# Ordering expert tiles by batch and weaving attention and routing between the tiles of two expert stages

## What was changed

A table of candidates, one per partition (expert, tile of the expert), is ranked with small matmuls after batches 3, 4 and 5 (first stage) or 3 to 7 (second stage), so that tiles that are full by then come first in the list; 13 and 21 tiles are listed early. From this order follows after how many tiles a batch's results are complete (`done_after`). All loops over tiles are unrolled, and `weave` emits half steps of both expert stages with the pieces of each batch's attention and routing between them. The gate and up products of a tile have one PSUM bank each instead of two; the result of the down projection and the transposed input share a bank. Loads in flight are up to 8 instead of 6. The bias of the projection is added by GpSimd into `XB` instead of by a matmul, and the exponentials of the second routing are GpSimd powers. The result row and its weight are read in place from the loaded tile, so two small copies per tile are gone. In the second stage six batches' results are loaded, summed and stored between the tiles.

```diff
-GROUPS = ((2, 2, 2, 2), (1, 1, 1, 1, 2, 2))
+GROUPS = ((1, 2, 1, 1, 3), (1,) * NB)
+LATE_GROUP = 5
-RING = 6
-PR = 3
-PB = 2
+RING = 8
+PR = 2
+CHECKS = tuple(tuple((m, full_after(m)) for m in ms) for ms in ((3, 4, 5), (3, 4, 5, 6, 7)))
+EARLY = tuple(c[-1][1] for c in CHECKS)      # (13, 21)
+def done_after(f, b):
+    m = max(b + 1, M0)
+    return min(NS, max(EARLY[f] + E, (m * TB * K + E * (P - 1)) // P))
+STEP0 = (4, 46)
+START = (58, 62, 66, 70, 74, 80, 88, 94)
+END = 2 * (STEP0[1] + NS + 2)
+OUT_STEP = tuple(done_after(1, b) + 3 + b // 2 for b in range(6))
...
-        gate_ps = banks[0:PB]
-        up_ps = banks[PB:2 * PB]
-        hT_ps = banks[4]
-        y_ps = banks[5][:, 0:C]
-        xT_ps = banks[6][:, 0:P]
+        gate_ps = banks[0]
+        up_ps = banks[1]
+        hT_ps = banks[2]
+        y_ps = banks[3][:, 0:C]
+        xT_ps = banks[3][:, C:C + P]
...
+        def weave(step, late, *stages):
+            for u in range(END):
+                for f in range(2):
+                    step(f, u // 2 - STEP0[f], u % 2)
+                for stage, at in late:
+                    if u == LATE + at:
+                        stage()
+                for stage, at in stages:
+                    if u - at in START:
+                        stage(START.index(u - at))
...
# GpSimd
+            def x_and_bias(b):
+                g.tensor_tensor(XB[:, b % 2, :, :], X[:, TPB * b:TPB * (b + 1), :],
+                                bproj_sb[:].unsqueeze(1).broadcast_to([P, TPB, C]), ALU.add).then_inc(xb_ready, 1)
+            def step(f, c, half):
+                if half == 0 and 0 <= c - 2 < ALWAYS:
+                    send(f, c - 2)
+                if half == 1 and c == ALWAYS + 2:
+                    alone(pool, f, lambda i: send(f, i))
+            late = [(lambda b=b, j=j: scatter(0, b, j), 6 + 2 * (TPB * (b - LATE_GROUP) + j))
+                    for b in range(LATE_GROUP, NB) for j in range(TPB)]
+            weave(step, late,
+                  (lambda b: scatter(1, b, 1), 17), (lambda b: scatter(1, b, 0), 16), (routing_exp, 13),
+                  (batch_rstd, 9), (x_and_bias, 2), (batch_rstd2, 1))
...
# TensorE
+            def step(f, c, half):
+                if half == 0:
+                    if 0 <= c + 1 < ALWAYS:
+                        gate(f, c + 1)
+                    if 0 <= c + 2 < ALWAYS:
+                        x_transpose(f, c + 2)
+                    if 0 <= c + 1 < ALWAYS:
+                        up(f, c + 1)
+                else:
+                    if 0 <= c < ALWAYS:
+                        h_transposes(f, c)
+                    if 0 <= c - 1 < ALWAYS:
+                        down(f, c - 1)
+                    if c == ALWAYS + 1:
+                        alone(pe, f, lambda i: tile(f, i))
...
-                    mm(proj_ps[:, j, :], attT[:, b % 2, j * P:(j + 1) * P], wproj_sb[:], start=True, stop=False)
-                    last = mm(proj_ps[:, j, :], ones_f[:], bproj_sb[:], start=False, stop=True)
+                    last = mm(proj_ps[:, j, :], attT[:, b % 2, j * P:(j + 1) * P], wproj_sb[:], start=True, stop=True)
```

More of the change, by code:

```diff
@@ L64, with full_after @@
 JITTER = 0.02
+UNSET = 99.0
+def full_after(m):
+    return -(-(m * TB * K - E * (P - 1)) // P)
+CHECKS = tuple(tuple((m, full_after(m)) for m in ms) for ms in ((3, 4, 5), (3, 4, 5, 6, 7)))
+EARLY = tuple(c[-1][1] for c in CHECKS)
+M0 = 3
+NM = NB - M0 + 1
+assert NS == 39 and EARLY == (13, 21) and P == E * TPE
+def done_after(f, b):
[3 more added lines that the diff above has]
+START = (58, 62, 66, 70, 74, 80, 88, 94)
+LATE = 4
+END = 2 * (STEP0[1] + NS + 2)
+AHEAD = 4
+OUT_STEP = tuple(done_after(1, b) + 3 + b // 2 for b in range(6))
+assert OUT_STEP == (32, 32, 33, 33, 34, 36)
+assert all(b2 - b1 >= 3 for b1, b2 in zip(START, START[1:]))
+assert all(START[m - 1] + 18 <= 2 * (STEP0[1] + c - AHEAD) for m, c in zip((3, 4, 5, 6, 7), (0, 5, 9, 13, 17)))
+assert START[NB - 1] + 18 <= 2 * (STEP0[1] + EARLY[1] - AHEAD)
 class Count:
@@ L149, in build @@
         slot = sb("slot", [P, NT, K], I32)
[L152 to L167, removed]
+        started = sb("started", [P, 2, NM], BF16)
+        is_full = sb("is_full", [P, 2, NM + 1], BF16)
+        new_full = sb("new_full", [P, 2, NM], BF16)
+        pos_step = sb("pos_step", [P, 1])
+        pos = sb("pos", [P, 2])
+        not_early = sb("not_early", [P, 1])
+        waiting = sb("waiting", [P, NM], BF16)
+        new_start = sb("new_start", [P, NM], BF16)
+        rank_new = sb("rank_new", [P, NM])
+        rank_sum = sb("rank_sum", [P, 1])
+        pos_late = sb("pos_late", [P, 1])
+        at_slot = sb("at_slot", [P, NS])
+        spare_here = sb("spare_here", [1, NS])
+        tile_tab = sb("tile_tab", [1, 2, K, NS], I32)
+        used_f = sb("used_f", [1, 2])
+        used_tab = sb("used_tab", [1, 2], I32)
         pad_tab = sb("pad_tab", [1, 2, E], I32)
[L169 to L174, removed]
+        xg = [sb(f"xg{f}", [P, RING, ROW]) for f in range(2)]
         xT_hi = sb("xT_hi", [C, PR, P], F32R)
@@ L179, in build @@
         hT = sb("hT", [P, PR, F])
-        y = sb("y", [P, RING, C])
+        y = [sb(f"y{f}", [P, RING, C]) for f in range(2)]
         xn2 = sb("xn2", [P, 2, TPB, C])
@@ L297, in group_of, with group_done, pipeline, alone @@
             return len(GROUPS[0]) * f + i + 1, range(ends[i] - GROUPS[f][i], ends[i])
-        def group_done(b, f, late=True):
+        def group_done(b, f):
             group, batches = group_of(b, f)
-            if b < batches.stop - 1 or b == NB - 1 and not late:
+            if b < batches.stop - 1:
                 return 0, 0
             return group, len(batches) * TPB
-        def pipeline(*stages):
-            for s in range(NB + max(lag for _, lag in stages)):
+        def pipeline(nb, *stages):
+            for s in range(nb + max(lag for _, lag in stages)):
                 for stage, lag in stages:
-                    if 0 <= s - lag < NB:
+                    if 0 <= s - lag < nb:
                         stage(s - lag)
[L315 to L321, removed]
-            used = engine.value_load(used_tab[0:1, f:f + 1], min_val=0, max_val=NS)
[L323 to L328, removed]
+        def weave(step, late, *stages):
[8 more added lines that the diff above has]
+                        stage(START.index(u - at))
+        def alone(engine, f, tile):
+            engine.wait_ge(tables_ready[f], len(CHECKS[f]) + 1)
+            used = engine.value_load(used_tab[0:1, f:f + 1], min_val=0, max_val=NS)
+            for c in range(ALWAYS, NS):
+                with engine.If(used > c):
+                    tile(c)
+        def scattered_upto(engine, f, n):
+            for s in range(RING):
+                if n > s:
+                    engine.wait_ge(y_scattered[f][s], 16 * ((n - 1 - s) // RING + 1))
         @block.sync
@@ L348, in _, with write_pads @@
                              pad_rows[:, E:E + SPARE, :]).then_inc(pads_written, 16)
[L350 to L365, removed]
+            def write_pads(f):
+                sp.wait_ge(pad_tab_ready, f + 1)
                 for e in range(E):
@@ new lines, in all_scattered, with load_results @@
+            def all_scattered(f):
+                scattered_upto(sp, f, ALWAYS)
+                used = nc.sync.value_load(used_tab[0:1, f:f + 1], min_val=0, max_val=NS)
+                for c in range(ALWAYS, NS):
+                    with sp.If(used > c):
+                        sp.wait_ge(y_scattered[f][c % RING], 16 * (c // RING + 1))
+            def load_results(f, b):
+                n = done_after(f, b)
+                if n > ALWAYS:
+                    all_scattered(f)
+                elif b == 0 or n > done_after(f, b - 1):
+                    scattered_upto(sp, f, n)
+                sp.dma_start(Y[:, TPB * b:TPB * (b + 1), :, :],
+                             results_tk[f][:, TPB * b:TPB * (b + 1), :, :]).then_inc(y_loaded[b], 16)
@@ L391, in _, with store_out @@
+            def store_out(b):
                 sp.wait_ge(x2_ready, NB + b + 1)
                 sp.dma_start(out[:, TPB * b:TPB * (b + 1), :], X[:, TPB * b:TPB * (b + 1), :]).then_inc(out_stored, 16)
+            def step(f, c, half):
+                if half == 0 and 0 <= c + AHEAD < ALWAYS:
+                    load_tile(f, c + AHEAD)
+                if c == ALWAYS - AHEAD and half == 1:
+                    alone(sp, f, lambda i: load_tile(f, i))
+                if f == 1 and half == 1:
+                    for b in range(len(OUT_STEP)):
+                        if c == OUT_STEP[b]:
+                            load_results(1, b)
+                        if c == OUT_STEP[b] + 3:
+                            store_out(b)
@@ L393, in _ @@
+            weave(step, ((lambda: write_pads(0), 6),),
+                  (lambda b: load_results(0, b), -4), (lambda b: write_pads(1) if b == NB - 1 else None, 18))
+            for b in range(len(OUT_STEP), NB):
+                load_results(1, b)
```

(151 more changed lines are left out.)

836 lines of the change are left out of this document (381 added, 455 removed).

## The computation

```python
x = x + 0.5 * ffn(layernorm(x))
x = x + attn(layernorm(x))
x = x + 0.5 * ffn(layernorm(x))
# ffn: scores = x @ gate_w.T; mult1, mult2, idx = sparse_mixer_top2(scores)
for e in range(8):
    w_tok = mult1 * (idx[:, 0] == e) + mult2 * (idx[:, 1] == e)
    out += w_tok[:, None] * ((silu(x @ w1[e].T) * (x @ w3[e].T)) @ w2[e].T)
# attn, for each batch: q, k = relu; v with a row of ones
vk = einsum('bhdn,bhne->bhde', v, k);  out = einsum('bhde,bhen->bhdn', vk, q)
out = out[:, :, :-1] / (out[:, :, -1:] + 1e-15);  out = out @ W_proj.T + b_proj
```

## The kernel as it stood

| what | value |
|---|---|
| median time | 356.75 us |
| span of the profiled execution | 356.6 us |
| TensorE (PE) busy | 283.3 us, 79% |
| VectorE (DVE) busy | 202.7 us, 57% |
| ScalarE (ACT) busy | 159.8 us, 45% |
| GpSimd (POOL) busy | 154.9 us, 43% |
| chain that ended last | PE 68%, issue 8%, DVE 7%, POOL 6%, DMA 6% |
| bias matmuls (L1181) in that chain | 2% |

### Profiler output for the unedited kernel

The page is one execution under the profiler, slowest core; times in us unless marked ns, Lnnn a source line. Parts: engine busy times, 40 slices in busy tenths (PEclk is TensorE's granted clock), DMA queues, the critical chain, the costliest instruction groups (busy, mean ns, idle before and its releaser), DMA issues.

```text
span 356.6 us, 7725 instructions
## 1 busy us (share of the span) xinstructions
PE 283.3 (79%) x1774; PEld 245.2 (69%) x1775; DVE 202.7 (57%) x934; ACT 159.8 (45%) x384; POOL 154.9 (43%) x185
## 2 busy tenths in 40 slices
PE   0542099899999999951999984897999999999910
PEld 0432068798889998941778863686998989898900
DVE  5879477345555555536578866773454555555425
ACT  3477054354544445522458633543444444454400
POOL 5677747533333333322133787675333333333310
PEclk9999999999999999995799985799899999999975
DMA  6995233221111111008000111432211111110047
GB/s 188 384 380 107 67 86 112 69 68 45 47 44 52 45 46 44 22 24 235 0 4 0 48 45 60 100 114 69 52 54 40 52 44 46 49 46 23 24 123 246
DMA packets 32830, 29.43 MB, mean 83 GB/s; under 512 B 4625, under 2 KB 27922, under 8 KB 32674
## 3 DMA queue, kind: packets, MB, share of 16 engines
q1 hardware_dynamic: 28418, 20.05, 19.9%
q0 software_dynamic: 4384, 9.05, 7.8%
HBM read 16.99 MB, written 12.09 MB: 82 GB/s over the span
## 4 chain that ended last, share of the span: by engine, by line
PE 68%; issue 8%; DVE 7%; POOL 6%; DMA 6%; ACT 2%; SPq 1%; POOLq 0%; DVEq 0%; ACTq 0%
PE bank L1080 17%; PE bank L1068 10%; PE bank L1070 9%; PE bank L1069 9%; PE bank L1102 8%; POOL sorted_rows L429 5%; PE bank L1057 3%; DMA results<-y,result_row 2%; PE bank L1136 2%; PE bank L1181 2%; DMA w_raw<-results 2%; PE bank L1010 1%; PE bank L1180 1%; PE bank L1163 1%; SPq L388 1%
## 5 line engine op out<-in xcount | busy, mean ns | idle before, releaser
L439 POOL DMA_INDIRECT results<-y,result_row x73 | 70.1, 960 | 125.8 <-DVE y L847 124.0
L508 ACT ACTIVATE hT<-bank 128x512 f32<-128x512 f32 x75 | 44.9, 599 | 106.6 <-PE bank L1102 106.6
L1080 PEld LDWEIGHTS bank<-w_sb,hT 128*128 128x128 f32 x584 | 76.3, 193 | 7.5 <-issue 2.1
L1080 PE MATMUL bank<-w_sb,hT 128*128 x584 | 78.2, 277 | 0.0
L823 DVE TENSOR_TENSOR h<-bank,silu 128x512 f32<-128x512 f32 x77 | 53.2, 691 | 41.2 <-PE bank L1070 41.2
L429 POOL DMA_INDIRECT sorted_rows<-xrow,slot x64 | 63.3, 990 | 26.4 <-issue 17.2
L1068 PE MATMUL bank<-w_hi,xT_hi 128*128 x154 | 69.2, 449 | 2.7 <-issue 2.4
L1070 PE MATMUL bank<-w_hi,xT_lo 128*128 x154 | 61.8, 401 | 0.0
L1069 PE MATMUL bank<-w_lo,xT_hi 128*128 x154 | 61.4, 399 | 0.0
L508 ACT ACTIVATE silu<-bank 128x512 f32<-128x512 f32 x77 | 46.1, 599 | 8.7 <-PE bank L1070 5.8
L817 DVE TENSOR_TENSOR xT_lo<-bank,xT_hi 128x128 fp32r<-128x128 f32 x78 | 22.5, 289 | 45.5 <-ACT xT_hi L508 45.5
(11 more groups left out here) (135 smaller groups left out, 328.9 us busy)
## 6 DMA issues: line engine op xcount, KB each, us to landing
xg<-sorted_rows SPq DMA_DIRECT2D x78, 65.0 KB, 1.9
w_raw<-w_in SPq DMA_DIRECT2D x16, 256.0 KB, 7.0
w_raw<-results SPq DMA_DIRECT2D x16, 256.0 KB, 5.1
w_sb<-w_in SPq DMA_DIRECT2D x1, 2048.0 KB, 13.7
results<-y,result_row POOLq DMA_INDIRECT x73, 2.2
sorted_rows<-pad_rows SPq DMA_DIRECT2D x16, 65.0 KB, 1.9
X<-x_in SPq DMA_DIRECT2D x4, 256.0 KB, 3.9
sorted_rows<-xrow,slot POOLq DMA_INDIRECT x64, 2.4
```

The costliest lines, as they stand in the source:

```text
L439: g.indirect_dma_start(out=results[f], out_offset=bass.IndirectOffsetOnAxis(ap=result_row[:, s:s + 1], axis=0), in_=y[:, s, :], in_offset= ...
L508: return nc.scalar.activation(out, in_, func)
L1080: last = mm(y_ps, hT[:, c % PR, j * P:(j + 1) * P], w2_sb[:, bass.ds(e, 1), j, :], start=(j == 0), stop=(j == FC - 1))
```

## On the chip

New time over old: 1.179, so slower.

The changed kernel takes 421.01 us (median of four runs, 419.84 to 421.71) where the kernel before, beside it, took 356.71 us (356.0 to 357.16): the ratio is 1.179, with a 95% interval of 1.176 to 1.183. It is slower by 64 us. The profiled execution took 419.84 us and its span is 418.1 us.

The account below looks back on a forecast made before the run. TensorE was taken to set the pace mid-stage (207 of 356.6 us), the change acting on the other 150 us. Terms falling away, together 41 us, against 12 us added by the weave, gave 327 us, between 306 and 349.

Parts of the forecast that it names:

- about four small operations (3 us): GpSimd while a batch is woven in: 3 us of near 10.6 us, beside four scatters and the sends of two tiles.
- about 1.5 us for each of eight batches, 12 us: Added cost of weaving batches between tiles, where busy GpSimd and in-order waits set the pace: 12 us in all.
- Tiles fill the idle 8 and 10 us between the stages: TensorE's idle time after the first stage and at the attention's end: tiles fill both, saving about 8 and 10 us.
- In-order waits between engines: While batches are woven in, these and busy GpSimd set the pace, gate and up banks being single: 12 us added.
- the other side: Strongest way to a slower kernel: every tile stretched, 56 us added over 73 tiles, ending near 371 us; slower: 0.10.
- The first tile starts 4 us earlier: Start of the expert stage: the first tile waits for three batches, not four, so about 4 us are saved.
- Late scatters spread between sends give back 7 us: Both expert stages: late scatters that held back result sends are spread between sends, saving about 7 us.
- Six batches' sums and stores ahead of the end, 6 us: Last 17 us, in which TensorE does nothing: six batches' sums and stores move ahead, saving about 6 us.
- The bias matmuls, 6 us: TensorE's bias matmuls, 2% of the chain, go to GpSimd, saving 6 us.

## Review

### Why the prediction failed

The forecast was 327 us, 306 to 349, faster with a chance of 0.88; measured were 421 us against 357. The main cause is that attention and routing, woven between the tiles, cost more than the idle time that they were to fill, and of that the largest single part is eight powers on GpSimd, 5.46 us each: with a subtraction in their place the kernel took 397.9 us, and with the exponentials back on ScalarE 399.8 us, so 21 to 23 of the 64 us are theirs. The second is the read of each tile's expert number by TensorE, exposed behind the down projection: read one tile earlier, 406.2 us, so 15 us. Both put right together gave 385.8 us, and 29 us remain: 18 where attention and routing are woven in, 8 in the first ten tiles, 8 in the tiles that run alone and 1 at the start, less 7 at the end.

The span grew by 61.5 us. Of these 45 lie between tile 28 of the first stage and tile 13 of the second, where attention and the second routing are woven in (the woven stretch: 137.5 us before, 182.1 after), 14 in the tiles that run alone, 9 in the first ten tiles and 1 at the start; the end gave 7 back. Point by point, as the prediction put it:

- GpSimd has "about four small operations (3 us)" for each batch, the weave costs "about 1.5 us for each of eight batches, 12 us". This term was mis-sized and is the step that failed first. The four took 7.6 us for a batch: two powers of two values per partition (0.70 us each), the bias (0.74 us) and the power of 32 values (5.46 us). VectorE waited for seven of the eight large powers, 22.2 us together, and GpSimd's next scatters and sends stand behind each. With 12 us for the weave, less 18 us of idle time filled and 6 us of bias matmuls, the woven stretch was to be some 12 us shorter; it is 45 us longer.
- Tiles fill the idle 8 and 10 us between the stages. The ten microseconds that were read for the second have 4.5 us of idle time at a clock of 0.53, so 10 us was more than they show. The idle time was there, but it was nearly all there was: in the stretch that the weave replaces, the kernel before kept TensorE busy for 115.9 of 137.5 us, 21.7 us idle. In the woven stretch of the changed kernel it is idle for 51.8 of 182.1 us, and busy 14.5 us longer at a mean granted clock of 0.81 (0.88 before). From 220 to 240 us it was busy for only 9.2 us, at a mean of 0.70; from 240 to 260 us it was granted 0.50 of full speed, the lower of its two levels (1.2 of 2.4 GHz). So on balance nothing was filled and 45 us were lost.
- In-order waits between engines were named, but priced at 12 us with the powers. Without the powers and with the early read, 18 us are still lost in that stretch: 13 are idle time of TensorE (34.3 against 21.7 us), the other 6 are longer busy time. Of the latter about 5 are an estimate of what the clock took: TensorE was busy for 29.1 us at the lower level there and for 19.1 us in the kernel before, at the same mean clock of 0.88, and at that level a group of transposes takes 0.85 us where it takes 0.43. With the attention and routing put between the stages, without tiles beside them and with the subtraction, the kernel took 438.0 us, 40 more than with the subtraction alone: weaving hides 40 us of this code. But there the stretch from the last tile of one stage to the first of the next took 128 us where the kernel before takes 74, with no engine busy over 61%, which fits pieces that form a chain through four engines in each half step. Which wait shows is incidental: with VectorE's weighting moved ahead of the attention pieces, the 12.3 us that TensorE waited for it went to 0.3, and 31.9 us of idle time were left where there were 34.3 (386.7 us in all); with the routing two half steps later, 33.3 us (381.1 us in all). That the chain's length is the cause is what these three runs agree with; what each link costs was not isolated, and a weave with fewer pieces in a half step was not run.
- "Shared banks and in-order waits stretch every tile from 2.83 to 3.6 us", the other side at 371 us. Tiles alone did slow, from 2.85 to 3.18 us, with VectorE and ScalarE idle for more than half of that time. The read was 0.14 us of it. The prediction named the shared bank, but not the way it acts here: TensorE's sequencer waits 0.94 us in each tile until VectorE has read the bank that the result shares with the transposed input (in the kernel before, with a bank each, 0.05 us), the engine stays mostly busy meanwhile, and the read that follows is exposed. The starts of the matmuls place the other 0.19 us: with the early read the first pass of the up product starts 0.33 us ahead of the second where it was 0.23 us (the input's transpose now stands between gate and up product), and the transposes of the hidden values start 0.33 us behind the last pass, where the moved read stands, and not 0.23. No run isolates these, and none gave the result and the transposed input a bank each. The other side was too near by 50 us because it had only this one mechanism and left out the powers.
- The first tile starts 4 us earlier since it waits for three batches: it starts 1.2 us later. TensorE waits there for the low parts of the expert weights, which VectorE finishes at 44.8 us (at 38.9 us in the kernel before), and not for the scatters.
- Late scatters spread between sends give back 7 us: tiles 1 to 10 take 8.6 us longer. SyncE's queue issues eight pad writes (a block of padding rows for each expert; 8.6 us, after waiting for the pad table) behind only six loads, ahead of those of tiles 7 and up. With these writes issued seven steps later, and both parts put right, these tiles took 28.3 us where they took 35.5 (27.5 us before), and the writes then held later tiles: only 1.3 us of the time went.
- Six batches' sums and stores ahead of the end, 6 us: right. From the last send of a tile to the end the kernel before takes 16.5 us, the changed one 10.5.
- The bias matmuls, 6 us: they are gone from the chain, but they lay in the stretch where TensorE now waits anyhow; no run shows what their going is worth.

The trace of the kernel before had the price of the powers, in two sizes of the same operation on GpSimd (behind the count: busy us, mean ns):

```profile
L421 POOL TENSOR_TENSOR rstd<-var_eps,minus_half 128x2 f32<-128x2 f32 x16 | 11.5, 725 | 29.0 <-DVE var_eps L915 14.9 <-DVE var_eps L965 13.9
L421 POOL TENSOR_TENSOR rstd<-var_eps,minus_half 128x4 f32<-128x4 f32 x4 | 4.1, 1016 | 3.9 <-DVE var_eps L634 3.9
```

Two more values cost 0.29 us; an estimate from that for 32 values is 5.1 us. The Trainium skill, page "GPSIMD Engine Reference", section 3.1, gives 2.6 cycles an element for an add; an estimate from it, at the 1.2 GHz that it names, is 32 x 2.6 / 1.2 = 69 ns for an add of this width. The trace has no add of that width; the subtraction took 248 ns in all, and the power 22 times as much. The bias, an add of 256 values, took 738 ns, against the subtraction 2.2 ns for each further value, and with that the page agrees; a power took some 70 times as much for each.

The exponentials were put on GpSimd at a price of 21 to 23 us, and on ScalarE they cost little: 0.23 us each and table loads of 1.28 us around them, with the time within 2 us of that with no exponential at all. The Trainium skill, page "ScalarE: Activation LUTs", section "What ACT_TABLE_LOAD costs", gives the same 1283 ns for a load; the 1380 ns of draining that it adds to a switch do not show here, where a load starts 0.01 us behind the activation ahead of it. That time fell where ScalarE had room.

### What to carry to other kernels

Price each operation that changes engine at its own shape from a row of that operation, and count how many engines wait for it; an operation that is cheap on two values is not on 32, and two sizes of it in one trace already give the price of a third. Before weaving one stage into another, subtract the bound engine's busy time from the stretch to be filled: here only 21.7 of 137.5 us were idle, and a schedule whose every half step runs through four in-order engines lost more than that. When a wait is taken away and the sum of idle time stays, look at the chain and not at the next wait. When busy time grows with nearly the same work, look at how much of it lies at the lower clock, and not at the mean clock of the stretch.

### What the runs showed of the hardware that was not expected

- GpSimd's power costs by the value: 0.72 us for 2 values per partition, 1.02 us for 4 and 5.46 us for 32, 0.15 to 0.16 us for each further value, where a subtraction of 32 takes 0.25 us.
- A register read of TensorE (0.30 us) can cost nothing or show, with the engine waiting for no other: moved from behind the down projection to behind the up product, it took a tile from 3.18 to 3.04 us. The kernel before reads twice in a tile with no gap behind either and had 2.85 us. What differs in the traces is the sequencer ahead of the read: held for 0.94 us in each tile for a bank in the changed kernel, for 0.05 us in the kernel before.
- The same mean granted clock over the woven stretch, 0.88, left TensorE busy for 19.1 us at the lower level in the kernel before and for 29.1 us with the exponentials on ScalarE and the early read.
